# Four pipeline steps per loop iteration on TensorE instead of two

## The chip, the cores and the metric

One core of one Trainium2 chip. The time is the device time of one execution in microseconds; given are three runs. One more execution was taken with the hardware profiler; all rows of the profile come from that one.

## The reference

The input is `x` of shape (2, 1024, 128): two sequences of 1024 tokens. With `F` the six-layer stack below and `A` a gated scan, the result is

```python
x = x + 0.5 * F(layernorm(x))
x = x + A(layernorm(x))
x = x + 0.5 * F(layernorm(x))
```

Each of the six layers of `F` does, on 16 heads of 64:

```python
x = attn_layer(shift_tokens(x), Wqkv, q_scale, k_scale, Wo) + x
x = ffn_layer(shift_tokens(x), ln_g, ln_b, W1, b1, W2, b2) + x
```

`shift_tokens` takes half of the channels from the token before. `attn_layer` projects to q, k and v (1024 wide each), normalises q and k per head, rotates them by position, attends in windows of 32 tokens to the own window and the one before, and projects back to 128. `ffn_layer` is a layer norm, a projection to 2 x 341, `a * gelu(gate)`, and a projection back. Both uses of `F` have the same weights.

## The kernel before

A tile is 128 tokens, so there are 16 tiles (`TILES`), and one pass over the stack is N = 6 x 16 = 96 tile-layers. The kernel runs that pass twice (h = 0 and 1), with the scan part between. All matmuls are fp32, but for the mask's.

The pass is a software pipeline written out by hand. In step s, each engine works on stages of several tile-layers at once: stage `L` handles tile-layer s - L. The lags are in the line `L_X, L_QKV, L_S, L_SM, L_AV, L_WO, L_F, L_F2 = 0, 1, 2, 3, 4, 4, 5, 6`. A pipeline thus has N + 6 = 102 steps, the first and last few of them partly empty.

On TensorE `step` (in the `block.tensor` function) issues in a fixed order: q/k projections into `proj` (L470), eight transposes of rotated q (`transpose_rot`, L481), 128 small matmuls that weight the values (`attend`, L522), the other projections, transposes of k, the output projection (L563), transposes of the probabilities (L571), the feed-forward's second projection (L578), the value projections (L476), two single transposes (L589, L597), the feed-forward's first projection (`hidden`, L489), and last `scores`: two bf16 matmuls that add the mask (L499) and 128 small matmuls of q with k (L507). The other four engines have a `step` of their own; semaphores between the engines set the order.

Five engines run their steps in hardware loops. ScalarE, VectorE, GpSimd and SyncE use `pipeline`: six straight steps, then one loop over the other 90 in iterations of `UNROLL` = 2 steps, then six straight ones. TensorE alone uses `pipeline_by_layer`, for `hidden` indexes the layer's weights by a number known when the program is built. It has `L_F + UNROLL` = 7 straight steps, then one loop for each of the six layers, in iterations of two steps, then straight steps up to step 101. Per pipeline the loops run 7, 8, 8, 8, 8 and 5 iterations, over steps 7 to 94.

In a loop, `Step` computes addresses and the values to wait for from the loop's register. `Step.val` keeps what was computed once in `memo` for the rest of the iteration, so that steps of one iteration share wait values. In straight code these are constants. Some waits stand in straight steps alone (`if k.reg is None`), since in the steady state others imply them. Even steps have two waits or register values that odd ones lack, among them `wait_even` ahead of `scores`.

Of the kernel before, what the change touches and what calls it, by code (L numbers as in the profile page):

```python
# [27 lines left out]
TILES = BATCH * POS  # L28
N = DEPTH * TILES
# [11 lines left out]
L_X, L_QKV, L_S, L_SM, L_AV, L_WO, L_F, L_F2 = 0, 1, 2, 3, 4, 4, 5, 6  # L41
FRONT = 6
UNROLL = 2

def macaron(nc, x_in, w_in, b_in, a_in, b_gain, w_out, b_out, w_qkv, q_scale, k_scale, w_o,
            ln_g, ln_b, w_1, b_1, w_2, b_2, c_rope, c_mask, c_ident, x2_dram, out):
    with ExitStack() as ctx:  # L48
# [200 lines left out]
        def pipeline(eng, h, step, prepare=None):  # L249

            first = h * N
            for s in range(FRONT):
                step(Step(eng, h, None, s, {}))
                if h == 0 and s == MLP_STEP and prepare is not None:
                    prepare()
            with eng.Fori(first + FRONT, first + N, UNROLL) as i:
                memo = {}
                for j in range(UNROLL):
                    step(Step(eng, h, i, j, memo))
# [4 lines left out]
        def pipeline_by_layer(eng, h, step, prepare=None):  # L264

            first = h * N
            at = L_F + UNROLL
            for s in range(at):
                step(Step(eng, h, None, s, {}))
                if h == 0 and s == MLP_STEP and prepare is not None:  # L270
                    prepare()
            for layer in range(DEPTH):
                many = (min(L_F + (layer + 1) * TILES, N) - at) // UNROLL * UNROLL
                odd = at % 2
                with eng.Fori(first + at - odd, first + at - odd + many, UNROLL) as i:
                    memo = {}
                    for j in range(UNROLL):
                        step(Step(eng, h, i, odd + j, memo, layer))
                at += many
            for s in range(at, N + L_F2):  # L280
                step(Step(eng, h, None, s, {}))
# [41 lines left out]
        for c in range(3):  # L323
            rows = min(FC, FH - c * FC)
            late_consts.append((w2v[0:rows, :, c, :], w_2[:, c * FC:c * FC + rows, :].rearrange("l p n -> p l n")))
            for a in range(2):
                at = a * FH + c * FC
# [126 lines left out]
        def _(pe):  # L454
# [182 lines left out]
            pe.wait_ge(c_zero, 1)  # L637
            pe.wait_ge(c_zero2, 1)
            pipeline_by_layer(pe, 0, step, prepare)

# [14 lines left out]
            for b in range(BATCH):  # L656
# [5 lines left out]
                last.then_inc(r_o, 1)  # L662
            pe.wait_ge(r_x2, BATCH)
            pipeline_by_layer(pe, 1, step)

# [494 lines left out]
```

## Time and profile before

| | us |
|---|---|
| median of 3 runs | 3624.75 |
| lowest and highest | 3624.67, 3629.21 |
| profiled execution, its own time | 3626.41 |
| span from its first to its last instruction | 3624.3 |
| TensorE busy | 3365.4 (93%) |
| VectorE busy | 2779.5 (77%) |
| ScalarE busy | 2422.0 (67%) |
| GpSimd busy | 2185.4 (60%) |
| mean granted TensorE clock | 0.989 |

The busy time of an engine is the union of its instructions; register, branch and semaphore instructions do not count as busy. A wait "<- issue" is idle time for which the profile shows no other engine or transfer that the engine waited for. PE is TensorE's matmul side, PEld its weight loads, which run beside the matmuls.

### The profile page before, as it was taken

Reading aid. Unit: us, or ns where it says so; the run is one execution under the profiler, and the core shown is the slowest. Engines: PE = TensorE matmul, PEld = TensorE weight load, DVE = VectorE, ACT = ScalarE, POOL = GpSimd, SP = SyncE. Lnnn points to the kernel's source line nnn. Section 1 sums busy time; section 2 is a strip of 40 time slices with the busy share of each in tenths; the row PEclk is TensorE's granted clock in tenths of the full one; section 3 lists DMA queues with packets and bytes.
Section 4 is the critical chain, followed back from the end, with each engine's and each line's share of the span. In section 5 each row is a group of like instructions: output and inputs, shape, how many; then the busy total and the mean of one; then the engine's idle time right before and its main releaser. Section 6 shows DMA issues by size and latency. Waiting matters only on the chain. (4 is left out here: it accounts for less than half of the span.)

```text
span 3624.3 us, 164641 instructions
## 1 busy us (share of the span) xinstructions
PE 3365.4 (93%) x63298; PEld 2479.2 (68%) x63490; DVE 2779.5 (77%) x6886; ACT 2422.0 (67%) x3751; POOL 2185.4 (60%) x1383
## 2 busy tenths in 40 slices
PE   2899999999999999999959999999999999999997
PEld 1577777777777777777736677777777777777776
DVE  2677877787877777778668787777787888778875
ACT  0567677777777776777616677777667777677775
POOL 2566666666666666666526666666666666666663
PEclk9999999999999999999979999999999999999998
DMA  3111111111111111111111111111111111111111
GB/s 99 32 47 42 46 45 42 45 43 48 44 46 42 45 43 46 45 43 45 49 36 43 43 45 46 42 46 43 45 45 43 45 42 46 43 48 43 46 43 55
DMA packets 202618, 165.45 MB, mean 46 GB/s; under 512 B 145401, under 2 KB 175229, under 8 KB 201981
## 3 DMA queue, kind: packets, MB, share of 16 engines
q1 hardware_dynamic: 193584, 160.31, 16.1%
q10 hardware_dynamic: 8909, 3.23, 0.4%
q8 instruction: 108, 1.77, 0.2%
q14 instruction: 17, 0.14, 0.0%
HBM read 35.48 MB, written 2.10 MB: 10 GB/s over the span
## 5 line engine op out<-in xcount | busy, mean ns | idle before, releaser
L1065 POOL TENSOR_TENSOR rot<-rot,swp 128x1024 f32<-128x1024 f32 x384 | 907.1, 2362 | 225.8 <-DVE rot L869 225.8
L470 PE MATMUL proj<-wq,xsT 128*128 (+1 forms) x1536 | 807.2, 637 | 111.9 <-ACT xsT L743 43.9
L673 ACT ACTIVATE sq<-proj 128x512 f32<-128x512 f32 x768 | 437.9, 596 | 566.4 <-PE proj L470 564.8
L1074 POOL TENSOR_TENSOR rot<-rot,rn 128x1024 f32<-128x1024 f32 x384 | 722.4, 1903 | 0.0
L1055 POOL TENSOR_TENSOR rt<-rt,half 128x1 f32<-128x1 f32 x192 | 105.3, 549 | 968.3 <-DVE rt L891 968.3
L863 DVE TENSOR_TENSOR swp<-proj,tab 128x512 f32<-128x512 f32 x768 | 524.0, 682 | 185.5 <-ACT sq L673 141.8
L944 DVE SCALAR_TENSOR_TENSOR hT<-proj,b1c,fg 114x128 f32<-114x128 f32 (+1 forms) x576 | 166.6, 345 | 468.4 <-ACT fg L737 460.9
L869 DVE TENSOR_TENSOR rot<-proj,tab 128x512 f32<-128x512 f32 x768 | 517.6, 674 | 3.3 <-PE tps L481 3.3
L470 PEld LDWEIGHTS proj<-wq,xsT 128*128 128x128 f32 x1536 | 248.2, 190 | 390.6 <-issue 341.0
L481 PEld LDWEIGHTS tps<-idf,rot 128*128 128x128 f32 x3072 | 361.5, 141 | 207.6 <-issue 203.5
L1059 POOL TENSOR_TENSOR prob<-prob,rr 128x1024 f32<-128x1024 f32 x192 | 365.3, 1903 | 184.3 <-DVE rr L903 184.3
L476 PE MATMUL proj<-wq,xsT 128*128 (+1 forms) x768 | 414.5, 622 | 23.3 <-DVE rot L869 6.2
L507 PEld LDWEIGHTS sps<-kT,qT 64*32 64x32 f32 x24576 | 357.1, 106 | 91.6 <-issue 91.6
L481 PE MATMUL tps<-idf,rot 128*128 128x128 f32 x3072 | 400.9, 274 | 4.5 <-POOL rot L1074 2.3
L507 PE MATMUL sps<-kT,qT 64*32 64x64 f32 x24576 | 389.7, 217 | 8.3 <-issue 8.2
L563 PE MATMUL ops<-wo,oT 128*128 (+1 forms) x3072 | 377.8, 277 | 6.3 <-ACT oT L695 6.3
L522 PE MATMUL ops<-pT,vb 64*64 64x32 f32 x12288 | 376.1, 220 | 1.9 <-issue 1.9
L522 PE MATMUL ops<-pT,va 64*64 64x32 f32 x12288 | 371.8, 219 | 0.9 <-issue 0.9
L563 PEld LDWEIGHTS ops<-wo,oT 128*128 128x128 f32 x3072 | 360.9, 193 | 6.7 <-issue 6.6
L522 PEld LDWEIGHTS ops<-pT,vb 64*64 64x64 f32 x12288 | 327.5, 135 | 34.3 <-issue 33.9
L489 PEld LDWEIGHTS proj<-xnT,w 128*114 128x114 f32 (+1 forms) x2304 | 276.2, 179 | 79.9 <-issue 52.8
L522 PEld LDWEIGHTS ops<-pT,va 64*64 64x64 f32 x12288 | 328.3, 135 | 1.1 <-issue 1.1
(103 smaller groups left out, 5604.7 us busy)
## 6 DMA issues: line engine op xcount, KB each, us to landing
vb<-va SPq DMA_DIRECT2D x192, 384.0 KB, 3.5
vb<-va SPq DMA_DIRECT2D x192, 128.0 KB, 3.4
wq<-in_L_ffn_Wqkv SPq DMA_DIRECT2D x95, 192.0 KB, 2.4
xs<-Z SPq DMA_DIRECT2D x384, 32.0 KB
xs<-Z SPq DMA_DIRECT2D x384, 28.0 KB
xs<-Z SPq DMA_DIRECT2D x384, 3.8 KB
xs<-Z SPq DMA_DIRECT2D x384, 0.2 KB
wo<-in_L_ffn_Wo SPq DMA_DIRECT2D x94, 64.0 KB, 1.9
```

The source lines that it names most:

```text
L470: mm(proj[:, c % 2, :], xsT[:, k.parity(L_QKV), :], wq2[:, bass.ds(w + c * 512, 512)], start=True, stop=True).then_inc(p_qkv[c], 1)
L476: mm(proj[:, c, :], xsT[:, k.parity(L_S), :], wq2[:, bass.ds(w + (4 + c) * 512, 512)], start=True, stop=True).then_inc(p_v[c], 1)
L481: last = tr(tps[:, p, :], rot[:, g * INNER + p * P:g * INNER + (p + 1) * P], idf[:, :])
L507: last = mm(sps[to:to + WIN, ty, p * 64:p * 64 + 64], qT[rows, p, w * WIN:(w + 1) * WIN], kT[rows, p, at:at + 2 * WIN], start=False, stop= ...
L522: last = mm(o4[hp * DH:(hp + 1) * DH, g, :], v, pT[rows, p, to:to + WIN], start=True, stop=True, skip_group_check=True)
L563: last = mm(ops[:, 0, 0:P], oT[:, p, :], wo[:, bass.ds(w + p * P, P)], start=(p == 0), stop=(p == PAIRS - 1))
L673: fn(sq[:, c * 512:(c + 1) * 512], proj[:, c % 2, :], ACT.Square).then_inc(a_sq[c], 1)
L863: v.tensor_tensor(halves(swp[:, c * 512:(c + 1) * 512]), swapped, tab[:, bass.ds(po + (2 * g + 1) * POS * DH, DH)] .rearrange("p (a d) -> ...
L869: v.tensor_tensor(heads(rot[:, c * 512:(c + 1) * 512]), heads(src), tab[:, bass.ds(po + 2 * g * POS * DH, DH)].unsqueeze(1) .to_broadcast( ...
L1059: g_.tensor_tensor(pr, pr, rr[:, :].unsqueeze(2).to_broadcast([P, HEADS, 2 * WIN]), ALU.mult).then_inc(g_nrm, 1)
L1065: g_.tensor_tensor(r, r, swp[:, g * INNER:(g + 1) * INNER], ALU.add).then_inc(g_add[g], 1)
L1074: g_.tensor_tensor(r, r, rn[:, g * HEADS:(g + 1) * HEADS].unsqueeze(2) .to_broadcast([P, HEADS, DH]), ALU.mult).then_inc(g_nm[g], 1)
```

## The change

A constant `PE_UNROLL = 4` takes the place of `UNROLL` in `pipeline_by_layer`, which only TensorE calls. The straight steps ahead of the loops become 9, the loops of the six layers run 3, 4, 4, 4, 4 and 2 iterations of four steps each over steps 9 to 92, and the straight steps behind start at 93. `odd` stays 1 at each loop. The loops of the other engines, all semaphores, tiles and operands stay.

```diff
--- before.py
+++ after.py
@@ -41,6 +41,7 @@
 L_X, L_QKV, L_S, L_SM, L_AV, L_WO, L_F, L_F2 = 0, 1, 2, 3, 4, 4, 5, 6
 FRONT = 6
 UNROLL = 2
+PE_UNROLL = 4
 
 
 def macaron(nc, x_in, w_in, b_in, a_in, b_gain, w_out, b_out, w_qkv, q_scale, k_scale, w_o,
@@ -264,17 +265,17 @@
         def pipeline_by_layer(eng, h, step, prepare=None):
 
             first = h * N
-            at = L_F + UNROLL
+            at = L_F + PE_UNROLL
             for s in range(at):
                 step(Step(eng, h, None, s, {}))
                 if h == 0 and s == MLP_STEP and prepare is not None:
                     prepare()
             for layer in range(DEPTH):
-                many = (min(L_F + (layer + 1) * TILES, N) - at) // UNROLL * UNROLL
+                many = (min(L_F + (layer + 1) * TILES, N) - at) // PE_UNROLL * PE_UNROLL
                 odd = at % 2
-                with eng.Fori(first + at - odd, first + at - odd + many, UNROLL) as i:
+                with eng.Fori(first + at - odd, first + at - odd + many, PE_UNROLL) as i:
                     memo = {}
-                    for j in range(UNROLL):
+                    for j in range(PE_UNROLL):
                         step(Step(eng, h, i, odd + j, memo, layer))
                 at += many
             for s in range(at, N + L_F2):
```

## Rows read from the trace of the kernel before

**Rows 1.** The page's parts 1 and 2: busy us (share) xinstructions; TensorE in 40 slices.

```profile
PE 3365.4 (93%) x63298; PEld 2479.2 (68%) x63490; DVE 2779.5 (77%) x6886; ACT 2422.0 (67%) x3751; POOL 2185.4 (60%) x1383
...
PE   2899999999999999999959999999999999999997
```

**Rows 2.** Waits of TensorE, whole span: us in total, times, longest us.

```profile
PE proj L470 <- ACT xsT L743: 43.9, 2, 43.4
PE proj L470 <- issue: 42.3, 88, 1.0
...
PE sps L499 <- issue: 21.3, 92, 0.7
...
PE sps L507 <- issue: 8.2, 9, 1.6
...
PE ops L522 <- issue: 2.9, 6, 1.4
```

**Rows 3.** Timeline of TensorE: start us, us, engine, line, operation xcount [idle before <- releaser].

```profile
1001.17 2.01 PE L507 MATMUL sps<-kT,qT 64*32 64x64 f32 x128
1003.63 1.98 PE L470 MATMUL proj<-wq,xsT 128*128 x4 [0.45 <-issue]
...
1018.84 2.01 PE L507 MATMUL sps<-kT,qT 64*32 64x64 f32 x128
1020.97 1.98 PE L470 MATMUL proj<-wq,xsT 128*128 x4
...
3145.67 1.98 PE L470 MATMUL proj<-wq,xsT 128*128 x4 [0.54 <-issue]
```

**Rows 4.** Busy us (x instructions) of PE, PEld, DVE, ACT, POOL; one old iteration.

```profile
3110.10:3145.70 35.60, 34.46 (x659) 25.44 (x661) 28.20 (x71) 25.19 (x39) 21.91 (x14) 1.00 0.14 38
```

**Rows 5.** The page: DMA packets, and part 3 on the instruction queue.

```profile
DMA packets 202618, 165.45 MB, mean 46 GB/s; under 512 B 145401, under 2 KB 175229, under 8 KB 201981
...
q8 instruction: 108, 1.77, 0.2%
```

**Rows 6.** DMA queues in 3072:3110 (first line), 3110:3358 (second) and 2788:2824 (third).

```profile
q8 instruction: 5, 0.08, 0.8%
...
q1 hardware_dynamic: 13320, 10.76, 15.9%
...
q8 instruction: 6, 0.10, 1.1%
```

**Rows 7.** Timeline of TensorE, 3072 to 3111: the end of a first pass.

```profile
3072.55 1.98 PE L470 MATMUL proj<-wq,xsT 128*128 x4 [0.45 <-issue]
...
3105.33 0.38 PE L499 MATMUL sps<-mask,idb 128*128 128x512 bf16 x1 [0.24 <-issue]
3105.64 2.01 PE L507 MATMUL sps<-kT,qT 64*32 64x64 f32 x127
3109.16 0.24 PE L507 MATMUL sps<-kT,qT 64*32 64x64 f32 x1 [1.51 <-issue]
3110.07 1.12 PE L470 MATMUL proj<-wq,xsT 128*128 x2 [0.67 <-issue]
```

**Rows 8.** DMA of 3106 to 3107.5, in 40 slices of 0.0375 us.

```profile
GB/s 0 0 0 0 0 0 0 0 0 0 0 0 0 0 0 2 1 3 1 1 0 0 0 0 0 437 0 0 0 0 0 0 0 0 0 0 0 0 0 0
...
q8 instruction: 1, 0.02, 3.8%
```

**Rows 9.** Waits of TensorE, 2788 to 2824, a first pass.

```profile
PE proj L470 <- issue: 1.1, 2, 0.6
PE sps L499 <- issue: 0.2, 1, 0.2
```

**Rows 10.** Waits of TensorE, 3110 to 3358, seven later passes.

```profile
PE proj L470 <- issue: 3.9, 7, 0.7
PE sps L499 <- issue: 1.4, 7, 0.2
```

## Prediction

> **What bounds the kernel now.** I read the page's totals first: TensorE is busy 3365.4 us of 3624.3 us, 93%, and no other engine is above 77% [rows 1]. The sliced profile shows it at 9 tenths nearly everywhere, with a dip in the middle, where the two pipelines meet. So what TensorE gains or loses inside a pipeline should be what the kernel gains or loses.
>
> Then the waits of TensorE [rows 2]. The largest wait on another engine is a single event of the fill (43.4 us). Within the loops the idle time is labelled "issue": the array waited for nothing the profile shows, that is, for its own instruction stream. One group has a telling count: 88 waits of 42.3 us together before the first projection matmul of a step (L470). Per pipeline the old loops run 7 + 4 x 8 + 5 = 44 iterations, 88 in all. The timeline shows the two kinds of step boundary side by side [rows 3]: from step to step inside an iteration, L507 ends at 1020.85 and L470 starts at 1020.97 (no idle worth listing); across an iteration's end the idle is 0.45 to 0.54 us. That is the price of a loop head: add, compare, branch, fresh registers. The 21.3 us before the mask matmul (L499) has its 0.2 us in the even step of each pair and belongs to the step, not to the loop.
>
> A third view is needed because the change doubles a body that is already long. One old iteration (two steps, 35.6 us) holds 659 matmul and 661 weight-load records, 1,320 instructions [rows 4]. Instructions come by DMA: queue 8 brought 108 packets, 1.77 MB, so 16 KB each [rows 5]. When do they come? In the stretch 3072 to 3110, the first pass of a layer's loop: 5 packets. In 3110 to 3358, seven further passes of that same loop: the list holds the data queue alone. The layer before had 6 packets in the 36 us of its first pass [rows 6]. So a two-step body of 5 to 6 blocks is fetched once and then repeated from a memory near the engine. Straight code and first passes make 8 + 12 = 20 full steps per pipeline, 40 in all, and 108 / 40 = 2.7 packets per step, which agrees, and some 245 of the 660 recorded instructions of a step to a block.
>
> A first pass isn't free. Starts of L470 give 3110.07 - 3072.55 = 37.52 us for a pair of steps that fetches, and 3145.67 - 3110.07 = 35.60 us for the next, which doesn't. The difference stands in one row: the last of 128 score matmuls comes 1.51 us late, with no releaser [rows 7]. The slice of DMA traffic around it shows the 16 KB packet starting at 3106.94, in the slice of 437 GB/s [rows 8]; the array resumed at 3109.16. Scores run through their 256 matmuls and loads in 2 us, faster than the next block arrives.
>
> **The change, part by part.** TensorE's loops alone change; SyncE, ScalarE, VectorE and GpSimd keep loops of two steps, and every semaphore, operand and order of work stays.
>
> *Fewer loop heads.* Straight steps ahead of the loop grow from 7 to 9; loops then run 3 + 4 x 4 + 2 = 21 iterations per pipeline, 42 in all. 88 - 42 = 46 heads go. A head idles 42.3 / 88 = 0.48 us, and a plain boundary some 0.1 us (ends and starts of rows 3: 0.12): 46 x 0.38 = -17.5 us, all on the path, as nothing else holds TensorE there. Wait values kept in registers are shared by four steps instead of two; they are computed while the array works, so beyond the heads I give this nothing. If their cover went they would cost tenths of a us per step, as before L499.
>
> *More straight steps.* Four per pipeline leave the loops. They do the same work, with some waits more, for things already done: 0.
>
> *More code.* The body becomes 2,640 matmuls and loads, about 11 blocks where it had 5 to 6. Does that still stay near the engine? The trace shows 6 blocks staying, and none of any longer body; that is the choice on which the forecast rests. If it does not stay, each iteration fetches everything again, and two prices follow.
>
> First, blocks fetched in sequence. All 192 steps then fetch, 192 x 2.7 = 518 packets instead of 108, 410 more. The stalls with label "issue" before L507 (8.2 us, 9 times) and L522 (2.9 us, 6 times) are the price that 108 packets have now [rows 2]: 11.1 / 108 = 0.10 us each. 410 x 0.10 = +42 us. Bounds: 0.03 (the first pass at 2788 fetched its 6 packets without any wait before L507 or L522 [rows 9]) and 0.20 (twice the mean; the bad one, 1.9 us for 5 packets, has 0.38, but every layer's loop has its own edges): +12 and +82 us.
>
> Second, the jump back. A next block can be asked for ahead of time, the head of a body 11 blocks behind hardly can. Taken jumps: 42 iterations less 12 last ones = 30. No jump in this trace misses, so I bound it. Below: from the packet's start to the array's restart, 3109.16 - 3106.94 = 2.2 us. Above: the 127 matmuls and as many loads ahead of the late one make one block, which thus began about at the mask matmul, at 3105.33; if the next block was asked for then, a fetch takes 3109.16 - 3105.33 = 3.8 us. Below nothing is excluded unless the jump finds its code, which is a rival. I take 3.3 us, nearer to the 3.8, since that row counts from the request as a jump would; the few tenths off are for the work still queued. 30 x 3.3 = +99 us (66 to 114).
>
> [...]
>
> The packets themselves cost other transfers little: 410 on top of 202,618 [rows 5]. What TensorE loses in these stalls it can't win back, as it has hardly any wait on others inside a loop that would shrink: the waits of 3110 to 3358 are "issue" alone [rows 10].
>
> **Sum**: -17.5 + 42 + 99 = +123.5 us. Against the profiled execution, 3626.4 us, that is 3749.9; its time is 1.7 us above the median of the runs, 3624.75, so I predict 3748 us, +3.4%. This case's own bounds: -17.5 + 12 + 66 = +60 (3685) and -17.5 + 82 + 114 = +179 (3803).
>
> **Rivals.**
> *The body stays resident* (the other side: faster). Then the heads' 17.5 us are won, and first passes fetch more: (12 + 24) x 2 = 72 steps' worth, 194 packets, 86 more, +9 us. Net -8.6 us: 3616 us, -0.24%. For it: 6 blocks stay with no sign of strain. [...]
> *The jump is free, the sequence is not.* If the head of the body is asked for early, only sequential stalls are added: -17.5 + 42 = +25 us, 3649 us. Against: nothing in the code announces the jump.
> *Part of the body stays.* If the tail of the body pushes out only its head, say half the blocks are fetched per pass, the jump costs as in the forecast and the sequence half as much: +99 + 21 - 17.5 = +102, 3727 us, inside the forecast's range and told from it by the packet count, about 310.
> *The change does nothing*: the loops would have to run as before; with 42 heads in place of 88 it does act, even where the sum is small.
>
> **Chances.** Not resident with a jump cost, whole or in part: 0.83. Free jump: 0.06. Resident: 0.11. A measurement here can tell about 0.2%, 7 us, from no change. The resident case straddles that line (3616 against 3617.5), so 0.07 faster and 0.04 within; slower 0.89. The range takes in the forecast's bounds and the free jump at the low end: 3648 to 3805.
>
> **What the changed profile would show.** The waits of TensorE: 42 "issue" waits before L470 in place of 88, of which 12 are of about 0.5 us and 30 of 3 to 4 us, some 115 us together. Instruction packets on queue 8: near 520 (some 310 if half the body stays, 194 if all), present in every stretch of a layer. "Issue" before L507 and L522 together near 50 us instead of 11. Busy times of all engines unchanged, TensorE's share down to 90%. Steps inside an iteration take 17.3 us as now (1020.97 - 1003.63) and 35.6 - 17.3 - 0.4 = 17.9 us. I am wrong if queue 8 stays silent after a layer's first pass; if it is busy and the 42 waits stay at half a us, the jump's price is wrong; if L507 and L522 wait much more than 80 us, the sequential price is.

## Result and the profile after

The change makes the kernel slower: 3826.05 us (median of 4 runs, 3822.77 to 3828.49) against 3624.71 us, a ratio of 1.0553 (95% interval 1.0534 to 1.0571), or +201 us. Forecast were +123 us, and 3805 us as the upper end. The profiled execution took 3826.27 us; all comparisons below are of spans, 3824.5 against 3624.3 us.

The page of the changed kernel, parts 1, 2 and 3, the same lines as in [rows 1] and [rows 5]:

```profile
PE 3431.0 (90%) x63298; PEld 2517.8 (66%) x63490; DVE 2784.9 (73%) x6886; ACT 2423.0 (63%) x3751; POOL 2185.4 (57%) x1383
...
PE   2898999999999999999959999899989999999998
...
q8 instruction: 579, 9.49, 1.0%
```

TensorE's share fell to 90%, as forecast, but its busy time didn't stay: 3431.0 us for 3365.4, with the same number of matmuls. The instruction queue brought 579 packets of 16 KB, called blocks below, where it had 108.

The waits of TensorE in the changed kernel (us in total, times, longest), beside [rows 2]. Lines are numbered one higher than before.

```profile
PE proj L471 <- issue: 148.0, 67, 7.4
...
PE sps L508 <- issue: 26.3, 28, 1.5
PE sps L500 <- issue: 17.8, 81, 0.7
...
PE proj L471 <- DMA wq<-in_L_ffn_Wqkv: 11.0, 7, 4.1
...
PE ops L523 <- issue: 9.0, 14, 1.4
```

These rows and the busy time hold the whole loss: before L471 "issue" +105.7, the waits put down to the weights' DMA +10.0 (1.0 before; 4.1 us long, at the same place, so I read most of them as the same stalls with another label), L508 +18.1, L523 +6.1, L500 -3.5, busy +65.6: together +202.0 us, for 200.2 us of span.

Where the changed loop jumps back, the timeline of TensorE (start us, us, line, operation, count, idle before) shows this, the first three lines for a usual jump and the last three for the longest kind:

```profile
669.79 1.51 PE L508 MATMUL sps<-kT,qT 64*32 64x64 f32 x94
675.88 3.45 PE L471 MATMUL proj<-wq,xsT 128*128 x4 [4.58 <-issue]
679.16 1.04 PE L482 MATMUL tps<-idf,rot 128*128 128x128 f32 x8
...
2701.46 2.02 PE L508 MATMUL sps<-kT,qT 64*32 64x64 f32 x128
2710.48 3.77 PE L471 MATMUL proj<-wq,xsT 128*128 x4 [7.00 <-issue]
2714.04 1.91 PE L482 MATMUL tps<-idf,rot 128*128 128x128 f32 x8
```

An idle of 4.58 us stands where [rows 3] has 0.45 us. And something not in the forecast: the four projection matmuls behind it take 3.45 us, where the same four took 1.98 us. Two stretches of the changed kernel (engines' busy us and counts, then PEclk, DMA share, GB/s), first those four matmuls, then four later ones of the same shape:

```profile
675.90:679.30 3.40, 3.40 (x6) 1.50 (x7) 0.00 (x0) 0.60 (x1) 0.00 (x0) 0.56 0.04 6
682.20:684.20 2.00, 2.00 (x6) 0.78 (x7) 2.00 (x6) 1.95 (x3) 0.55 (x1) 1.00 0.00 0
```

The granted clock is 0.56 in the first and 1.00 in the second: behind this stall the clock records of the trace have 0.50 for 3.4 us, from 675.5 on, and 1.00 after that. Here the transposes behind are back at their usual 1.04 us for eight. At most jumps they are not:

```profile
369.62 3.78 PE L471 MATMUL proj<-wq,xsT 128*128 x4 [4.33 <-issue]
373.19 1.92 PE L482 MATMUL tps<-idf,rot 128*128 128x128 f32 x8
```

Last, the queues of a later pass of one changed loop, 829 to 895, to set beside the second line of [rows 6], where such passes fetched nothing:

```profile
q1 hardware_dynamic: 3234, 2.82, 15.7%
q8 instruction: 10, 0.16, 1.1%
```

### The profile page after: what moved, and what is told of

Its sections match the earlier page's. It is cut to its first block and busy times, and to the rows that moved or that the text cites. A ratio compares the mean times of both kernels' runs of the same rounds, so it can differ in the third digit from the quotient of the medians.

```text
span 3824.5 us, 164331 instructions
## 1 busy us (share of the span) xinstructions
PE 3431.0 (90%) x63298; PEld 2517.8 (66%) x63490; DVE 2784.9 (73%) x6886; ACT 2423.0 (63%) x3751; POOL 2185.4 (57%) x1383
## 5 line engine op out<-in xcount | busy, mean ns | idle before, releaser
L471 PE MATMUL proj<-wq,xsT 128*128 (+1 forms) x1536 | 852.3, 669 | 228.9 <-issue 148.0
L471 PEld LDWEIGHTS proj<-wq,xsT 128*128 128x128 f32 x1536 | 264.7, 200 | 520.4 <-issue 467.2
L482 PEld LDWEIGHTS tps<-idf,rot 128*128 128x128 f32 x3072 | 376.8, 146 | 223.6 <-issue 219.3
L477 PE MATMUL proj<-wq,xsT 128*128 (+1 forms) x768 | 411.8, 621 | 21.5 <-DVE rot L870 6.5
L508 PEld LDWEIGHTS sps<-kT,qT 64*32 64x32 f32 x24576 | 359.8, 106 | 108.3 <-issue 108.3
L508 PE MATMUL sps<-kT,qT 64*32 64x64 f32 x24576 | 395.4, 217 | 26.3 <-issue 26.3
L482 PE MATMUL tps<-idf,rot 128*128 128x128 f32 x3072 | 415.5, 280 | 3.1 <-POOL rot L1075 2.3
L523 PE MATMUL ops<-pT,vb 64*64 64x32 f32 x12288 | 379.8, 221 | 6.4 <-issue 6.2
L523 PE MATMUL ops<-pT,va 64*64 64x32 f32 x12288 | 376.3, 220 | 3.2 <-issue 2.8
L523 PEld LDWEIGHTS ops<-pT,vb 64*64 64x64 f32 x12288 | 329.5, 135 | 41.3 <-issue 40.9
L523 PEld LDWEIGHTS ops<-pT,va 64*64 64x64 f32 x12288 | 331.3, 136 | 3.3 <-issue 3.3
```

What stands on the lines that cost most here:

```text
L471: mm(proj[:, c % 2, :], xsT[:, k.parity(L_QKV), :], wq2[:, bass.ds(w + c * 512, 512)], start=True, stop=True).then_inc(p_qkv[c], 1)
L477: mm(proj[:, c, :], xsT[:, k.parity(L_S), :], wq2[:, bass.ds(w + (4 + c) * 512, 512)], start=True, stop=True).then_inc(p_v[c], 1)
L482: last = tr(tps[:, p, :], rot[:, g * INNER + p * P:g * INNER + (p + 1) * P], idf[:, :])
L508: last = mm(sps[to:to + WIN, ty, p * 64:p * 64 + 64], qT[rows, p, w * WIN:(w + 1) * WIN], kT[rows, p, at:at + 2 * WIN], start=False, stop= ...
L523: last = mm(o4[hp * DH:(hp + 1) * DH, g, :], v, pT[rows, p, to:to + WIN], start=True, stop=True, skip_group_check=True)
```

## Experiments

All were compared with the kernel before in runs on the same chip. Two theories stand behind most of them. **A**: the body no longer stays near TensorE, and the loss is a price per taken jump (idle and slow matmuls), with a small one per block. **B**: the loss comes with each streamed block or step.

**Eight steps per iteration**, which leaves 8 taken jumps of 30 and streams as many steps:

```diff
-PE_UNROLL = 4
+PE_UNROLL = 8
```

> PE_UNROLL = 8: 20 loop heads, of which 8 are reached by a taken jump (4 per pipeline), and a body of some 21 blocks. Theory A (a price per taken jump, 4.4 us of idle time over a usual head plus 1.6 us of half clock, about 6.2 us in all): 3624.7 + 8 x 6.2 + 24 for the stalls inside dense code - 68 x 0.38 for heads = 3672 us (3660 to 3690). Theory B (a price per block streamed): every step streams as in the changed kernel, so 3800 us or more.

3671.0 us (3666.79 to 3682.53), ratio 1.0138 (1.0119 to 1.0156). Theory A said 3672. The waits and part 3 of this kernel:

```profile
PE proj L471 <- issue: 46.6, 58, 4.6
...
PE sps L508 <- issue: 23.4, 30, 1.3
...
q8 instruction: 537, 8.80, 1.0%
```

Nearly as many blocks as in the changed kernel (537 for 579), and a loss of 45 us in place of 201. That rules out B. TensorE's busy time is 3381.7 us, 16.3 us more than in the kernel before, or 2.0 us for each of the 8 jumps.

**No loop at all**:

```diff
-            at = L_F + PE_UNROLL
-            for s in range(at):
+            for s in range(N + L_F2):
                 step(Step(eng, h, None, s, {}))
                 if h == 0 and s == MLP_STEP and prepare is not None:
                     prepare()
-            for layer in range(DEPTH):
...
```

> All 102 steps of both pipelines on TensorE in straight code, no loop and no registers. Theory A: no jump and no head, so 88 x 0.38 = 33 us and most of the 21 us before the mask matmul are won, against about 24 us more stalls inside the dense scores and value matmuls: 3600 us (3585 to 3615), below the kernel before. Packets about 520. Theory B (price per block streamed): 3800 us or more.

3581.29 us (3579.23 to 3585.2), ratio 0.9883 (0.9866 to 0.9899): faster than both kernels, and below the forecast's range. Its page and waits:

```profile
PE 3355.1 (94%) x63298; PEld 2483.9 (69%) x63490; DVE 2783.1 (78%) x6886; ACT 2422.1 (68%) x3751; POOL 2185.2 (61%) x1383
```

```profile
PE proj L459 <- ACT xsT L732: 44.2, 2, 43.6
PE sps L496 <- issue: 36.6, 45, 1.2
```

The 42.3 us of loop heads and the 21.3 us before the mask matmul have left the top of the list. What streaming costs is in the second line: 36.6 us in the scores, where [rows 2] has 8.2. The 21.3 us before the mask matmul, which I had put down to the step, are 1.5 us here, where the step has constants in place of registers. So they are most likely the registers' price too; that wasn't tested apart. It leaves an odd fact: two steps per iteration is better than four, and no iteration at all is better than two.

```diff
-                with eng.Fori(first + at - odd, first + at - odd + many, PE_UNROLL) as i:
+                with eng.bass.Fori(first + at - odd, first + at - odd + many, PE_UNROLL,
+                                   engines=bass.OrderedEngineSet([eng.engine]), hint_back_edge=True) as i:
```

 Instruction packets stay near 580. Theory B (streaming the longer body slows the steps themselves, wherever the jump is): the time stays above 3780 us.

3776.61 us (3767.32 to 3782.72), ratio 1.0424 (1.0406 to 1.0441). That is far from the 3632 to 3645 of A, and at B's bound of 3780, with two of the four runs above it: this run alone doesn't tell A from B. The hint takes off 50 us of 201, and the branches that were to take 0.2 us take 1.1 to 4.2. Its waits, and three boundaries in its timeline:

```profile
PE proj L472 <- DMA wq<-in_L_ffn_Wqkv: 70.5, 29, 4.3
PE proj L472 <- issue: 51.0, 53, 5.6
```

```profile
812.01 1.55 PE L472 MATMUL proj<-wq,xsT 128*128 x3 [3.04 <-DMA wq<-in_L_ffn_Wqkv]
...
2826.26 1.98 PE L472 MATMUL proj<-wq,xsT 128*128 x4 [1.52 <-DMA wq<-in_L_ffn_Wqkv]
...
2901.90 2.07 PE L472 MATMUL proj<-wq,xsT 128*128 x2 [5.30 <-issue]
```

The two labels together are 121.5 us, for 159.0 in the changed kernel. In the packet records of the trace, a 16 KB block starts about 0.2 us after the start of the branch at 808.7, and the array waits 3.0 us; it starts 1.3 us before the branch at 2824.5, and the wait is 1.5 us. In the changed kernel two blocks start around each taken jump, the second 0.9 to 2.1 us after the start of the branch, and the branch ends 2.3 to 3.3 us after that second start. With the hint a branch ends 2.3 to 2.9 us after the last block before its end has started, and that start lies 0.3 to 1.3 us before the branch at ten of the 30 jumps, within 0.5 us of it at fourteen, and 1.0 to 1.9 us after it at six. So at 24 jumps the block is fetched sooner, I take it when the last block of the body is entered, and that block is over before the fetch is. The third line is the price on the other side: where this hinted loop ends and runs on, the wait is 5.3 us. A block starts 2.3 us after the start of the branch there, and the array resumes 3.3 us later; I take it that now the code behind the loop is what hasn't come. That the hint works by this timing is read from the trace and wasn't tested apart.

> The kernel before with the same extra instruction at each head of its two-step loops. Theory A: the code is resident and the jump finds it anyway, so only the instruction itself is added, 88 times at most 0.1 us: 3625 to 3634 us, packets stay at 108. If hints helped in some other way (the branch of 0.22 us itself), it would be below 3615 us.

3638.05 us (3636.2 to 3639.81), ratio 1.0032 (1.0019 to 1.0044), 109 blocks. The hint adds 12.4 us over 88 iterations, 0.14 us each, which puts the time 4 us above the range expected, and does nothing for code that is there anyway.

**Idle time without a fetch**, to tell what slows the matmuls behind a missed jump. In the kernel before, at each iteration's head:

```diff
+                    for _ in range((0, 20, 40, 60, 90, 0)[layer]):
+                        eng.wait_ge(c_zero, 1)
                     for j in range(UNROLL):
```

(two such waits become one instruction: in the padded kernels below, 240 waits more are 120 records more).

> The kernel before (two steps per iteration, code resident) with waits on a semaphore that is already there at the head of each iteration, some 10, 20, 30 and 45 wait instructions in the loops of layers 1, 2, 3 and 4: idle time of TensorE with no fetch in it, about 0.1 us each. Theory A (an idle of the length of a missed jump is followed by matmuls at half the granted clock, whatever it was idle for): heads of about 1.5, 2.5, 3.5 and 5 us; in layer 4 the four matmuls after the head take about 3.4 us in place of 1.98 and the granted clock behind them is 0.5; in layer 1 nothing of that. Packets stay near 110. Time about 3825 us. Theory B (the long matmuls after a missed jump come from instructions arriving late): the four matmuls take 1.98 us in all layers, and the time is the added idle alone, about 3795 us.

3894.19 us in the one run. Timeline, the head of an iteration in layer 1 and one in layer 4, then stretches in them with the clock, 1.00 and 0.50:

```profile
578.88 1.98 PE L472 MATMUL proj<-wq,xsT 128*128 x4 [1.68 <-DMA wq<-in_L_ffn_Wqkv]
580.70 1.04 PE L483 MATMUL tps<-idf,rot 128*128 128x128 f32 x8
...
1584.33 3.78 PE L472 MATMUL proj<-wq,xsT 128*128 x4 [5.46 <-issue]
1587.90 1.91 PE L483 MATMUL tps<-idf,rot 128*128 128x128 f32 x8
```

```profile
579.00:580.80 1.80, 1.80 (x5) 0.79 (x6) 0.96 (x2) 0.60 (x1) 0.00 (x0) 1.00 0.18 41
1584.40:1587.90 3.50, 3.50 (x4) 1.33 (x5) 0.00 (x0) 0.60 (x1) 0.00 (x0) 0.50 0.00 0
```

Behind 1.7 us of idle the four matmuls took 1.98 us, behind 5.5 us they took 3.78, with no instruction packet near. It held at 15 of the 16 heads of layer 1 (1.6 to 1.8 us of idle, full speed) and at all 16 of layer 4 (5.4 to 5.6 us, slow). So the slow matmuls are the granted clock's doing, and it fell behind idle without any fetch: late instructions aren't needed for it. (The first row shows the label at work as well: the engine held by its own waits, and "DMA" named.) The time was 70 us above theory A's figure: the idle came out longer than planned, and the clock fell behind the idle of layers 2 and 3 also, 2.8 and 3.8 us, at 15 of 16 heads each, which I had not counted. The length of the idle doesn't decide alone: in the hinted kernel's first pipeline, waits of 2.9 to 3.5 us left the matmuls behind them at full speed at 7 jumps and slow at 7.

**How much code stays.** Two kernels, both the kernel before with waits at the end of each iteration of the first pipeline, in numbers that differ by layer:

```diff
                         step(Step(eng, h, i, odd + j, memo, layer))
+                    if h == 0:
+                        for _ in range((0, 880, 1120, 1400, 2000, 0)[layer]):
+                            eng.wait_ge(c_zero, 1)
```

> The kernel before with waits on a semaphore that is already there at the end of each iteration of the first pipeline, so many that the body of two steps has about 1,840, 1,960, 2,100 and 2,400 instructions in the loops of layers 1, 2, 3 and 4; each wait costs about 0.1 us, so the kernel is some 2.2 ms longer and its time tells nothing. Theory A (the memory near TensorE holds about 2,048 instructions, and a longer body loses its head): branches of 0.2 us and no packet after the first pass in layers 1 and 2, branches of 2.5 us or more and packets in each pass in layers 3 and 4. Theory B (what counts is not the number of instructions but the four steps): all branches stay at 0.2 us.

The records of one iteration count 1,842, 1,962, 2,102 and 2,402 instructions. All four fetched in every pass: 63, 70, 70 and 84 blocks over seven passes. (The one run took 6141.75 us, 2.5 ms of it from the padding.) So A was right that size matters and wrong in the limit: 1,842 was already too much.

The second kernel (4421.65 us in its one run) has 200, 320, 480 and 640 waits.

> As pads, with bodies of about 1,500, 1,560, 1,640 and 1,720 instructions in the loops of layers 1 to 4 of the first pipeline; the time tells nothing. Theory A (the memory holds eight blocks of 256, one of which is taken by the block behind the loop, fetched ahead when the last one is entered; so a body stays while it touches at most seven blocks, 1,537 instructions wherever it begins and up to 1,792 where it begins on a block's edge): layer 1 resident (branches of 0.2 us, no packets after its first pass), layers 3 and 4 resident only by luck of position. Theory B (the limit lies just above the 1,400 of the kernel before, or the padding itself stops a body from staying): branches of 3 us or more in layer 1 too.

The queues in the later passes of layer 1 (1,502 instructions), 2 (1,562), 3 (1,642) and 4 (1,722) in turn:

```profile
q1 hardware_dynamic: 11664, 9.45, 12.0%
...
q1 hardware_dynamic: 11664, 9.45, 10.6%
...
q1 hardware_dynamic: 11664, 9.45, 8.7%
q8 instruction: 54, 0.88, 0.9%
...
q1 hardware_dynamic: 11664, 9.45, 8.0%
```

1,502 and 1,562 stay, 1,642 is fetched anew, 1,722 stays. A limit on size alone can't give that; a number of blocks can, with the body's place against their edges deciding. The packets bear it out. In its first pass the loop of 1,642 brought 7 blocks and that of 1,722 only 6 (windows 1257 to 1319 and 1792 to 1862), each on top of the one it began in: 8 blocks touched and 7. And the 54 blocks of six later passes are 9 per pass, the 8 of the body and one more. It fits eight blocks held, of which one is needed for the code behind the loop. The end of the loop of layer 4, of whose body seven blocks stay, shows that one: no packet starts from 1840.1 to its last branch, at 2366.05; the next starts at 2368.2, and up to 2376 no record of TensorE starts more than 0.9 us after the one before, where a jump that lacked its block ended 2.3 us or more after the block's packet had started. So the code behind the loop was there, and the packet is of a block further on. That the ninth fetch of layer 3's passes brings the same code for its loop is argued.

How many instructions a block holds is read from the straight version, which runs each instruction once: its trace has 129,857 records of TensorE, weight loads and the sequencer's included, and 508 blocks, 255.6 to a block. With 256 instructions per block, an estimate: seven blocks hold a body of up to 1,537 instructions wherever it begins, and up to 1,792 where it begins on an edge. Eight blocks are 2,048, the figure that A had for a body.

**A cut through the dense code.** The straight version's 36.6 us in the scores invited a try: the scores in two halves, with `hidden(k, 0)` between.

```diff
                 if k.on(L_F):
                     k.wait(a_xnT, L_F)
-                    for a in (1, 0):
-                        k.wait(a_v[a], L_S)
-                        hidden(k, a)
+                    k.wait(a_v[1], L_S)
+                    hidden(k, 1)
...
-                    scores(k)
+                    scores(k, 0)
+                if k.on(L_F):
+                    k.wait(a_v[0], L_S)
+                    hidden(k, 0)
+                if k.on(L_S):
+                    scores(k, 1)
```

> The straight version with the 128 score matmuls in two halves of 64 and the feed-forward's second group of six matmuls between them, so that the dense run of 256 instructions is cut by 0.9 us of slow ones. Theory A (the 36.6 us of issue stalls in the scores are blocks that are run through before the next has come): they fall to 5 to 20 us and the time to 3555 to 3572 us. Theory B (they are due to something else, such as queue limits): the time stays within 5 us of 3581.

3687.24 us (3682.48 to 3687.86), ratio 1.0174 (1.0157 to 1.0191): 106 us slower than the straight version. The waits:

```profile
PE sps L488 <- issue: 114.0, 183, 0.7
...
PE sps L496 <- issue: 11.4, 28, 0.9
```

The stall of the scores did fall as A said, from 36.6 to 11.4 us. But a new one of 114.0 us stands before the mask matmul, 0.6 us in nearly every step. "Issue" misleads here: in the trace's records of TensorE's sequencer, which has the waits and branches, a wait for `a_kT` and `v_rs` ahead of the mask took 1.03 us at 1028.68. `v_rs` is VectorE's reciprocal square root, which uses part of `sps` as scratch, and which the twelve matmuls of `hidden` had covered; six don't. That it is `v_rs` and not `a_kT` stands in the trace's semaphore updates: the last update of `v_rs` came 0.03 us before the wait ended, that of `a_kT` 5.3 us before, and so it is, within 0.04 us for `v_rs` and 4.5 us or more for `a_kT`, in all 94 of the long waits for these two. So this run supports A's account of the scores' stall, and its time came out wrong for another wait.

## Why the prediction was wrong

**What held.** The bound (TensorE), the mechanism (11 blocks don't stay, a price per jump and one per block), the sign, and the two rivals' failure: the queue is busy in every pass, and the jump isn't free. The rows before showed six blocks staying and nothing of where that ends; the padded kernels showed bodies of seven blocks staying and one of eight fetched in each pass. Behind the twelve last iterations, where the jump back isn't taken, seven idles are of 0.4 to 0.6 us, as a head had before; four are shorter, and one is of 1.5 us. Inside an iteration most steps have their old lengths, 17.3 to 17.4 and 17.8 to 17.9 us.

**The jump's price was too low.** The step "I take 3.3 us, nearer to the 3.8" failed. The mean idle before the first projection behind the 30 taken jumps is 4.8 us (3.9 to 7.4), 4.3 us above a usual head, so +130 us and not +99. Two things in the trace account for it. The two bounds came from a fetch in sequence; at a jump, the block behind the loop had been asked for as well. In the packet records of each jump two 16 KB blocks start, 0.8 to 3.8 us apart. The five branches whose blocks start less than 1.2 us apart take 4.6 to 4.8 us, the fourteen with 2 us or more between them 3.6 to 4.4, and in the padded kernels, where the tail of the loop is long, they take 3.3 to 3.9 us. That the first fetch holds up the second is argued from this and wasn't tested apart. And in one loop (three jumps, 7.0 to 7.4 us, the first at 2710) a second block is missed right behind the jump: packets start 1.7 and 4.7 us after the branch, and the sequencer stops again after one instruction. I had allowed for neither above 3.8 us.

**The clock was left out.** "Busy times of all engines unchanged" is the sentence that failed worst. From the start of the first projection matmul behind a taken jump to the start of the transposes 3.4 us pass in the mean, where it is 1.8 us behind a head that doesn't stall: 1.6 us x 30 = 48 us of the 65.6 us by which busy time grew. In 23 of the 30 cases the eight transposes behind them are slow too, up to 1.92 us for 1.04; over all 30 that is 16 us more. Together 64 of the 65.6 us stand right behind the jumps, 2.1 us each, and eight steps per iteration had 2.0 each. (By line, with overlaps counted twice, the score and value matmuls grew as well, by 13.9 us, for which I have no cause shown.) The run with idle time alone shows that the clock falls behind idle of this length without any fetch.

**The price per block was too high.** "410 x 0.10 = +42 us" measured +24.2 us (L508 and L523) for 471 more blocks, 0.05 us each. Why is open: perhaps the straight and first-pass steps that gave 0.10 had a larger share of bad places than the loops, and the straight version, with 41.2 us in the same two rows for 508 blocks, has 0.08. The lower bound of 0.03 was not worked out from [rows 9], which give nothing at all for six blocks; the measured value lies inside the bounds all the same. A block number near 520 came out at 579: most later iterations bring 13 blocks, where 2.7 per step make 11. I put the rest down to the block that the jump lands in the middle of, and the block behind the loop, in each pass.

Put together: 123 us forecast, +31 for the jumps, +66 for the busy time (the clock's 64 and 2 left over), -18 for the blocks: 202 us, for 201 us between the medians. Both large errors are of one kind, costs of a stall beyond its own fetch, and the range had no term for them, though its jump price had only an assumed upper end.

**Heads** are a term that I can check only in a sum: 17.5 us were expected to be won. With +130 for the jumps that makes +112.5 us before L471, where the waits show +115.7. Eight steps per iteration and the straight code, whose forecasts used the same 0.38 us a head, came out 1 us and 19 us below them.

## What to carry to other kernels

Before unrolling a hardware loop, count the body's instructions on its busiest engine, weight loads included, and see in the profile's instruction queue whether later passes fetch anything: a body that stops staying resident makes each jump back cost here 4.3 us more idle and 2.1 us for the half clock behind it. Past that point the number of taken jumps is what counted here (30 of them lost 201 us, 8 lost 45 us), so a fully straight program can beat both; here it is 1.2% faster than the kernel before. And when TensorE is bound, price a stall of several us twice: its idle, and the slower matmuls behind it (in the run with idle alone 5.5 us had that second price and 1.7 us had not).

## What the runs showed that I had not expected

- Straight code of 508 fetched blocks ran 44 us faster than loops that fetch 108. Streaming cost little where nothing jumps: 41.2 us in the score and value matmuls, 0.08 us a block.
- A two-step body stays at 1,502, 1,562 and 1,722 instructions and does not at 1,642: its place counts beside its size.
- Announcing the jump didn't hide it here: 50 us of 201 came back, and the loops' ends got slower, up to 5.6 us.
- Behind 5.46 us of idle made of satisfied waits and the loop's head, the granted clock was 0.50 and four matmuls took 3.78 us for 1.98.
